# Projection stores in 8 KB runs, and a routing scatter cut in two halves

## The edit

Two things. First, Q and K halves go to one DRAM tensor `qk`, laid out by row, chunk and kind, so that a tile's store is one transfer with 8,224 bytes in a run; the one-place shift between the kinds is made by writing the staging buffer one column further, ScalarE carries the last column over, and the entries of place 0 are written from SBUF in the last chunk of a batch. V is stored in runs of 2 KB. The attention stage's loads follow the new layout, and `kmax` gets its sinusoids from `kexp` by a copy on VectorE. Second, slots are kept by lower and higher expert number: 32 scatters send the rows for the lower one in the routing stage, and 32 for the higher one are issued by GpSimd at the start of the expert stage. SyncE, which moves the blocks' inputs and outputs, runs `early` blocks of expert 0, waits for the 32, and goes on. Expert 0 is given 7 units of 128 rows at least. ScalarE and VectorE split the weights of experts 0 and 1 in the routing stage, and SyncE issues their loads.

```diff
-W = S + 8
+CW = CH + 2
 BLK = 256
-UNITS = NTOK * 2 // P + 3 * E
+UNITS = NTOK * 2 // P + 3 * E + 4
 NBLK = UNITS // 2 + E
 SCALE = 1.0 / float(DK) ** 0.5
...
-        stg = sb("stg", [P, 2, 8, CH], F16)
+        stg = sb("stg", [P, 2, 8, CW], F16)
...
-                        q = g["qs"].rearrange("k r n -> r k n")
-                        sp.dma_start(q[bass.ds(row, P), 0:4, ch * CH + 1:(ch + 1) * CH + 1],
-                                     stg[:, ht, 0:4, :]).then_inc(stored[ht], 16)
-                        o = 1 if ch == 0 else 0
-                        sp.dma_start(q[bass.ds(row, P), 4:6, ch * CH + o:(ch + 1) * CH],
-                                     stg[:, ht, 4:6, o:]).then_inc(stored[ht], 16)
-                        k = g["ks"].rearrange("k r n -> r k n")
-                        sp.dma_start(k[bass.ds(row, P), :, ch * CH:(ch + 1) * CH],
-                                     stg[:, ht, 6:8, :]).then_inc(stored[ht], 16)
+                        sp.dma_start(g["qk"][bass.ds(row, P), ch].rearrange("r k n -> r (k n)"),
+                                     stg[:, ht].rearrange("p k n -> p (k n)")).then_inc(stored[ht], 16)
+                        if ch == NCH - 1:
+                            sp.wait_ge(stored[ht], OUT * (b * NCH + 1) + OUT)
+                            with nc.allow_non_contiguous_dma(reason="place 0 is the last token"):
+                                for dst, src in ((slice(0, 4), slice(0, 4)), (slice(4, 6), slice(2, 4))):
+                                    sp.dma_start(g["qk"][bass.ds(row, P), 0, dst, 0:1], stg[:, ht, src, CH:CH + 1]
+                                                 ).then_inc(place0_in, 16)
                         sp.wait_ge(v_copied, st + 1 + 2)
-                        for i in range(2):
-                            tok = ch * CH + (2 * ht + i) * P
-                            for_quads = g["vs"].rearrange("(a t) n -> t a n", t=S)
-                            sp.dma_start(for_quads[tok:tok + P, bass.ds(b * NQ, NQ), :],
-                                         vst[:, ht, i].rearrange("p (a c) n -> p a (c n)", a=NQ)
-                                         ).then_inc(v_stored[ht], 16)
+                        tok = ch * CH + 2 * ht * P
+                        sp.dma_start(g["vs"][tok:tok + 2 * P, bass.ds(b * NQ * P, NQ * P)].rearrange("(i p) n -> p i n", p=P),
+                                     vst[:, ht].rearrange("p i c n -> p i (c n)")).then_inc(v_stored[ht], 16)
 
             for s in stored:
                 sp.wait_ge(s, OUT * (B * NCH + 1))
-            with nc.allow_non_contiguous_dma(reason="one column"):
-                q = g["qs"]
-                for dst, src in ((0, 0), (1, 1), (2, 2), (3, 3), (4, 2), (5, 3)):
-                    sp.dma_start(q[dst, :, 0:1], q[src, :, S:S + 1]).then_inc(place0_in, 16)
-            sp.wait_ge(place0_in, 6 * 16)
+            sp.wait_ge(place0_in, 4 * B * 16 + 16)
...
+            act.wait_ge(kexp_zero, 1)
             load_sinusoids(act, d, ops["kexp"], ops_in)
...
+                        act.wait_ge(stored[ht], OUT * use + OUT)
+                        if ch == 0:
+                            act.wait_ge(place0_in, 4 * 16 * b + 16)
+                        nc.scalar.activation(stg[:, ht, 0:4, 0:1], stg[:, ht, 0:4, CH:CH + 1], ACT.Copy
+                                             ).then_inc(carried, 1)
                         act.wait_ge(qk_ready, st + 1)
-                        act.wait_ge(stored[ht], OUT * use + OUT)
-                        nc.scalar.activation(stg[:, ht, 0, :], pq[:, ht, 0, :], ACT.Identity, bias=bias[:, 0, ht:ht + 1]
+                        act.wait_ge(carried, st + 1)
+                        nc.scalar.activation(stg[:, ht, 0, at_place], pq[:, ht, 0, :], ACT.Identity, bias=bias[:, 0, ht:ht + 1]
                                              ).then_inc(first_hi, 1)
-                        nc.scalar.activation(stg[:, ht, 6, :], pq[:, ht, 2, :], ACT.Copy).then_inc(first_hi, 1)
+                        nc.scalar.activation(stg[:, ht, 6, at_token], pq[:, ht, 2, :], ACT.Copy).then_inc(first_hi, 1)
                         act.wait_ge(v_ready, st + 1)
                         act.wait_ge(v_stored[ht], VOUT * use + VOUT)
                         nc.scalar.activation(vst[:, ht, :, :, 0:DK],
...
+            nc.vector.memset(ops["kexp"][0:NSPLIT], 0.0).then_inc(kexp_zero, 1)
+            nc.vector.memset(stg[:, :, :, :], 0.0).then_inc(stg_set, 1)
             nc.vector.memset(vst[:, :, :, :, :], 0.0).then_inc(vst_ready, 1)
...
-                eng.dma_start(kmax[32 * part3:32 * part3 + DK, h], g["ks"][half, bass.ds(it * 4 * DK + h * DK, DK)]
-                              ).then_inc(kmax_in[h], 16)
+                eng.dma_start(kmax[32 * part3:32 * part3 + DK, h].rearrange("r (c n) -> r c n", c=NCH),
+                              g["qk"][bass.ds(it * 4 * DK + h * DK, DK), :, 6 + half, 0:CH]).then_inc(kmax_in[h], 16)
 
         def load_kexp(eng, it, s):
 
             cols = slice(s * CH, (s + 1) * CH)
             for part3, half in ((0, 0), (1, 1), (2, 0)):
-                src = g["ks"][half, bass.ds(it * 4 * DK, 4 * DK), cols]
+                src = g["qk"][bass.ds(it * 4 * DK, 4 * DK), s, 6 + half, 0:CH]
                 eng.dma_start(kexp[32 * part3:32 * part3 + DK, :, cols], src.rearrange("(h r) n -> r h n", h=QUAD)
                              ).then_inc(kexp_in[s], 16)
             eng.dma_start(vals[:, 4 * s:4 * s + 4].rearrange("p k h d -> p k (h d)"),
-                         g["vs"][bass.ds(it * S + s * CH, CH)].rearrange("(k p) n -> p k n", p=P)
+                         g["vs"][s * CH:(s + 1) * CH, bass.ds(it * P, P)].rearrange("(k p) n -> p k n", p=P)
...
+            act.wait_ge(kmax_set, 1)
             load_kmax(act, 0, 0)
-            load_sinusoids(act, d, kmax, kmax_set)
...
+            nc.vector.tensor_copy(kmax[0:NSPLIT], kexp[0:NSPLIT]).then_inc(kmax_set, 1)
...
+def load_early(eng, bounds):
+    return eng.value_load(bounds[0:1, 3 * E:3 * E + 1], min_val=1, max_val=NBLK)
...
+            load_weights(sp, d, w, 0, 0)
+            load_weights(sp, d, w, 1, 1)
             sp.wait_ge(bounded, 1)
             limits["SP"] = load_bounds(sp, bounds)
+            limits["early"] = load_early(sp, bounds)
 
         @block.scalar
         def _(act):
-            load_weights(act, d, w, 0, 0)
-            load_weights(act, d, w, 1, 1)
             act.wait_ge(shifted, 1)
             nc.scalar.activation(expd[:, :, :], work[:, :, :], ACT.Exp).then_inc(exped, 1)
 
-            act.wait_ge(w["in"][0], 48)
-            for n in range(3):
-                last = nc.scalar.activation(w["half"][:, 0, n, 0, :], w["raw"][:, 0, n, :], ACT.Copy)
-            last.then_inc(w["high"], 1)
+            for par in range(2):
+                act.wait_ge(w["in"][par], 48)
+                for n in range(3):
+                    last = nc.scalar.activation(w["half"][:, par, n, 0, :], w["raw"][:, par, n, :], ACT.Copy)
+                last.then_inc(w["high"], 1)
...
+            link(V.tensor_scalar(need[:, 0, 0:1], need[:, 0, 0:1], 7.0, None, ALU.max))
...
-                V.tensor_copy(slots[:, k, :], slotf[:, k, :]).then_inc(placed, 1)
-                dve.wait_ge(placed, k + 2)
 
 
             for k, op in enumerate((ALU.min, ALU.max)):
                 link(V.tensor_tensor(ends[:, k, :], slotf[:, 0, :], slotf[:, 1, :], op))
-                V.tensor_copy(slots[:, 2 + k, :], ends[:, k, :]).then_inc(placed, 1)
-                dve.wait_ge(placed, k + 4)
+                V.tensor_copy(slots[:, k, :], ends[:, k, :]).then_inc(placed, 1)
+                dve.wait_ge(placed, k + 2)
...
+            aside(V.tensor_scalar(bounds[:, 3 * E:3 * E + 1], whole[:, 0:1], -2.0, None, ALU.add))
...
-            dve.wait_ge(w["high"], 1)
-            for n in range(3):
-                last = V.tensor_tensor(w["half"][:, 0, n, 1, :], w["raw"][:, 0, n, :], w["half"][:, 0, n, 0, :], ALU.subtract)
-            last.then_inc(w["low"], 1)
+            for par in range(2):
+                dve.wait_ge(w["high"], par + 1)
+                for n in range(3):
+                    last = V.tensor_tensor(w["half"][:, par, n, 1, :], w["raw"][:, par, n, :], w["half"][:, par, n, 0, :],
+                                           ALU.subtract)
+                last.then_inc(w["low"], 1)
...
-            for k in range(2):
-                pool.wait_ge(placed, k + 2)
-                for t in range(NT):
-                    pool.indirect_dma_start(out=g["xs"], out_offset=bass.IndirectOffsetOnAxis(ap=slots[:, k, t:t + 1], axis=0),
-                                            in_=x1[:, t, :], in_offset=None).then_inc(sent, 16)
+            pool.wait_ge(placed, 2)
+            for t in range(NT):
+                pool.indirect_dma_start(out=g["xs"], out_offset=bass.IndirectOffsetOnAxis(ap=slots[:, 0, t:t + 1], axis=0),
+                                        in_=x1[:, t, :], in_offset=None).then_inc(sent, 16)
```

(64 more changed lines are left out.)

## The computation

```python
def attention(x):                                    # x [2, 2048, 256], 16 heads of 16
    Q, K, V = heads(x @ Wq), heads(x @ Wk), heads(x @ Wv)
    r = sinusoids(S, dk)
    scores = (Q K^T + u K^T + rel_shift(Q r^T + v r^T)) / sqrt(dk)
    return merge(softmax(scores) @ V) @ Wo + bo
def experts(x):                                      # 8 experts, 256 -> 1024 -> 256, top 2 of 8
    probs = softmax(x @ router_w.T); keep the 2 largest as gates
    return sum over e of gate_e * (((gelu(x @ wg_e.T + wg_b_e) * (x @ w1_e.T + w1_b_e)) @ w2_e.T) + w2_b_e)
x = layernorm(x + attention(x))
x = layernorm(x + experts(x))
```

## Baseline

| what | before |
|---|---|
| median of three runs (lowest to highest) | 2737.75 us (2734.47 to 2745.13) |
| the profiled execution: its time, its span | 2736.75 us, 2734.9 us |
| busy share of the span: PE, DVE, ACT, POOL | 87%, 74%, 54%, 38% |
| ScalarE waiting for the stores of `stg`, projection stage | 47.2 us in 14 waits |
| ScalarE waiting for the stores of `vst`, projection stage | 11.8 us in 10 waits |
| stores of `stg` in the projection stage, issue to landing | 6.8 to 7.9 us (512 KB or 256 KB each) |
| DMA rate in the slices from 230 to 270 us, where zeros are stored from SBUF (4 KB a partition) | 374 to 412 GB/s |
| first expert's first matmuls; the next expert's weights begin to be split | about 2107 us; about 2188 us |
| matmuls of the experts from 2110 to 2150 us (144 in a block of 256 rows) | 350 in 40 us |
| ScalarE: last weight load issued, then the exp of the routing | 1987.8 us, 1989.09 us |

### Its profile

The page is one execution under the profiler, slowest core; times in us unless marked ns, Lnnn a source line. Parts: engine busy times, 40 slices in busy tenths (PEclk is TensorE's granted clock), DMA queues, the critical chain, the costliest instruction groups (busy, mean ns, idle before and its releaser), DMA issues. The chain is left out here.

```text
span 2734.9 us, 59197 instructions
## 1 busy us (share of the span) xinstructions
PE 2390.0 (87%) x18056; PEld 1256.4 (46%) x18056; DVE 2022.8 (74%) x4449; ACT 1472.1 (54%) x1981; POOL 1037.7 (38%) x1295
## 2 busy tenths in 40 slices
PE   5729999999999999999999999997801999999991
PEld 2313333333334334333333433332701888888881
DVE  4539998998998998998998999990640566565555
ACT  3412666666666666666666666666210444444443
POOL 5624243234234234224324323323247253222374
PEclk9855999999999999999999999999955999999995
DMA  8999212002012011011111101000143222221154
GB/s 214 220 163 332 84 28 58 16 28 58 16 28 58 16 28 52 22 27 47 27 27 41 33 25 39 23 1 23 49 156 139 79 84 84 78 80 40 34 91 136
DMA packets 184093, 190.29 MB, mean 70 GB/s; under 512 B 37528, under 2 KB 165528, under 8 KB 183704
## 3 DMA queue, kind: packets, MB, share of 16 engines
q1 hardware_dynamic: 151240, 116.37, 17.2%
q0 software_dynamic: 15696, 41.02, 4.7%
q10 hardware_dynamic: 16896, 29.63, 3.6%
HBM read 115.65 MB, written 70.90 MB: 68 GB/s over the span
## 5 line engine op out<-in xcount | busy, mean ns | idle before, releaser
L766 DVE TENSOR_REDUCE part<-mx_ps 128x1 f32<-128x512 f32 (+1 forms) x2048 | 1240.3, 651 | 125.7 <-PE mx_ps L539 99.9
L710 ACT ACTIVATE prob<-sc_ps 128x1024 f32<-128x1024 f32 x1024 | 992.0, 1021 | 464.5 <-PE sc_ps L564 275.8
L539 PE MATMUL mx_ps<-kmax,qop 96*128 96x512 f16 (+3 forms) x2400 | 709.6, 348 | 51.9 <-DMA qop<-scratch_qs 47.9
L576 PE MATMUL acc<-prob,vals 128*32 128x512 f32 x4096 | 545.5, 605 | 6.0 <-POOL prob L837 6.0
L809 POOL TENSOR_SCALAR_AFFINE_SELECT prob<-prob 128x256 f32<-128x256 f32 x256 | 104.6, 408 | 1006.6 <-ACT prob L710 1006.6
L539 PEld LDWEIGHTS mx_ps<-kmax,qop 96*128 96x128 f16 x2400 | 209.4, 97 | 595.1 <-DVE part L766 331.2
L1369 PE MATMUL gu<-xh,half 128*128 128x256 f16 (+1 forms) x3744 | 391.0, 259 | 5.8 <-DVE xh L1473 5.8
L564 PE MATMUL sc_ps<-qop,kexp 97*128 97x512 f16 (+3 forms) x1280 | 360.3, 347 | 4.0 <-ACT joint L710 0.8
L1369 PEld LDWEIGHTS gu<-xh,half 128*128 128x128 f16 x3744 | 329.2, 98 | 42.8 <-issue 8.7
L561 PE MATMUL sc_ps<-qop,kexp 97*128 97x512 f16 (+3 forms) x1152 | 328.0, 348 | 3.9 <-ACT prob L710 3.1
L1422 ACT ACTIVATE act_out<-gu,ball 128x256 f32<-128x256 f32 (+1 forms) x312 | 139.5, 447 | 299.8 <-PE gu L1369 298.6
(11 more groups left out here) (152 smaller groups left out, 2050.7 us busy)
## 6 DMA issues: line engine op xcount, KB each, us to landing
qop<-scratch_qs SPq DMA_DIRECT2D x480, 64.0 KB, 2.3
raw<-in_w ACTq DMA_DIRECT2D x16, 1024.0 KB, 10.6
scratch_xs<-zero POOLq DMA_DIRECT2D x23, 528.0 KB, 13.9
scratch_ys<-zero POOLq DMA_DIRECT2D x22, 512.0 KB, 34.4
xin<-scratch_xs SPq DMA_DIRECT2D x41, 256.0 KB, 2.7
scratch_qs<-stg SPq DMA_DIRECT2D x16, 512.0 KB, 6.8
scratch_vs<-vst SPq DMA_DIRECT2D x32, 256.0 KB, 7.5
raw<-in_wg ACTq DMA_DIRECT2D x8, 1024.0 KB, 5.1
```

Of the source, the lines that this page charges most:

```text
L539: last = nc.tensor.matmul(bank[:, col:col + width], q(cls), kmax[0:NSPLIT, h, run[0] * P:run[0] * P + width], start=True, stop=True, skip_ ...
L576: last = nc.tensor.matmul(acc[32 * h:32 * h + 32, :], vals[:, key_block(c, step), h, :], prob[:, (2 * step + h // 2) % NP, h % 2, :], star ...
L710: nc.scalar.activation(into, sc_ps[:, pair, :, :], ACT.Exp, scale=SCALE).then_inc(exped, 1)
L766: nc.vector.reduce_max(into, mx_ps[:, pos % NM, 0:width], AX).then_inc(slot_free, 1)
```

## On the chip

Faster: a run takes 2.9% less time than it did.

The changed kernel takes 2659.94 us (median of four runs, 2654.72 to 2663.12) against 2740.03 us of the kernel before (four runs, 2734.47 to 2745.13): a ratio of 0.9706, with a 95% interval of 0.9680 to 0.9732. The profiled execution took 2663.12 us, span 2661.3 us, with 90% of it busy on TensorE (before: 87%).

A forecast was written before the change was run, and what follows sets the result against it. The prediction took matmuls to fill 87% of the span and the change to act in two stretches not bound by them. From 2737.75 us it took 35 for projection and 40 for routing: about 2663 us, range 2640 to 2690.

The forecast's parts named there:

- The staging buffer sets the stage's pace: Projection: the staging buffer's write, store and reuse chain falls from 16 to near 13 us per two tiles, about 30 us less.
- the gain of this move at the stage's end: End of projection: the six column copies, 4 us to issue and 3 us to land, go: 7 us.
- Long pieces: Projection stores: as zeros in 4 KB pieces move at 374 to 412 GB/s, 1 MB should land in about 5 us, not 8.
- new memsets and the copy of the sinusoids: Projection estimate: these additions may give back 2 us of the gain.
- its rival: Attention: K in 1 KB pieces and strided V lose 11 us a turn, 88 us, about 2751 us; chance of slower 0.02.
- 32 scatters were to take 41 us off: Routing: half of the 64 scatters, 1.28 us each with nothing else working, leave the path: 41 us.
- less 4 for slower ones and for the minimum of the slots: Routing: slots by minimum come 1 us later and VectorE's longer splitting slows some scatters: 4 us back.
- The exp no longer behind six weight loads: Routing: the exp waited until ScalarE had issued six weight loads; SyncE takes them: 5 us more gained.
- The other 32: Expert 0: the remaining scatters need 41 to 55 us beside its work, which lasts some 80 us.
- stall: Expert 0: a stall of 0 to 5 us expected from the scatters issued beside it.

The follow-up runs named there:

- projection part alone: Kernel before with only the change's projection and attention edits, routing and experts as before: 2700.67 us against 2739.48 us, ratio 0.9856.
- routing part alone: Kernel before with only the change's routing, expert and last stage edits, projection and attention as before: 2696.04 us against 2739.48 us, ratio 0.9836.

## Looking back

### Why the prediction was right, and which of its steps were not

**The main cause.** Two gains that add up. Q is no longer stored as short runs at odd places (no multiples of 32 bytes), and K goes with it in the same long runs: a tile's store landed in 4.3 us, where three transfers of 6.8 to 7.9 us had kept the staging buffer, and two tiles took 12.5 us where they had taken 16. And 32 of 64 scatters left the path: from the first scatter to the last on it is 38.6 us less. With the projection part alone the kernel took 2700.67 us and with the routing part alone 2696.04 us, against 2739.48 us: 38.8 and 43.4 us. The prediction had 35 and 40, and 2663 us for the sum against a measured 2659.94.

**The staging buffer sets the stage's pace: held, with a loose sum.** The prediction took two tiles from 16 us to 13, and 30 us off the stage. The working gives less: 1.5 us a tile is 24 us over 16 tiles. The 30 comes from taking 16 tiles of 6.5 us from the whole stretch of 35 to 168 us, whose end is the issue of the column copies, 9 us after the last tile's store began (158.82). From the first tile's store to the last tile's the stage took 123.5 us before and 96.5 after: 27.0 us less. Two tiles took 12.5 us in the steady part and 17.5 once, between the two batches. There SyncE now writes the entries of place 0 from the staging buffer, and ScalarE waited 6.8 us before it used the buffer again; TensorE fell idle for 6.9 us and the granted clock of the window from 70 to 94 us was 0.79. Much of this wait is the program's own: both halves of the channels count their place-0 stores on one semaphore, and ScalarE waits for all four of them. By the semaphore events those of its own half had landed at 76.5 us; it went on at 80.92, after those of the other half, issued at 76.26. A semaphore for each half was not tried. The prediction booked only the gain of this move at the stage's end, as 7 us; that stretch gave 9.9.

**"Long pieces" was the wrong reason for the faster store.** The prediction reasoned from zeros stored in 4 KB pieces that a run of long pieces would land in 5 us rather than 8. The time came out near (4.3 us); the reason was wrong, and that part of the hit is luck. With the changed kernel's single store cut into runs of 1,280 bytes that begin on multiples of 256 bytes, the kernel took 2663.18 us; cut into runs of 1,028 bytes at odd places, 2741.21 us, and a packet took 115 ns instead of 55. V points the same way: its runs were aligned before, and going from 512 to 2,048 bytes gained nothing (2658.56 us with V stored in runs of 512 bytes, 2659.94 with 2,048). The two cut layouts also differ in the distance from row to row (4,112 and 5,120 bytes), and no run sets that apart; in the first tile of the kernel before, K's aligned packets took 73 ns in the same 2.5 us in which Q's at odd places took 151, with rows 4,096 and 4,112 bytes apart, so the odd place is the likelier cause. Whether the start or the 4-byte tail of a 1,028-byte run is at fault wasn't tried apart either. The Trainium skill, page "DMA: Bandwidth & Descriptors", section "How a descriptor splits into AXI transactions", says that reads are cut at multiples of 256 bytes, so that a descriptor that starts off them pays for bytes it doesn't use. The runs here agree in kind for writes, and by more than a partial piece of 256 bytes would cost: 115 ns for 1,028 bytes, 55 for 1,280. Its section "Specifications" says that transfers under 512 bytes are done by read-modify-write; no run here shows that. The 8,224-byte runs do not all begin on multiples of 256 bytes either, only on multiples of 32, and moved 25.4 bytes a ns. That they do well because they have two ends, where eight short runs have sixteen, is argued, not shown.

**Two gains ahead of the attention loop were not forecast.** The prediction expected new memsets and the copy of the sinusoids to give back 2 us; they gained. The first matmul came 6.4 us sooner, because ScalarE now waits for a memset before it issues the sinusoid loads, and the last weights (Wk, Wv) landed in 4.5 and 5.4 us instead of 12.2 and 12.4. Only 1.8 us of this reached the stage's first store (35.37 us before, 33.62 after): ScalarE then waited 5.1 us for the second chunk of x, and GpSimd behind it 4.0. And `kmax` gets its sinusoids by a 3.13 us copy in place of three loads in front of the key loads: from the stage's first load to its first matmul 11.7 us instead of 18.6. With both undone the first matmul of the projection was back at 20.89 us, and the first of attention came 8.9 us later than in the changed kernel.

**Attention gave back 14.9 us: not in the sum.** The prediction named this stage as its rival, for loads of K in 1 KB pieces and strided V, at 11 us for each of 8 turns. The loss was 12.8 us in the loop, nearly all at its back edges, where a turn ends and the next begins. There TensorE stands still beside a fetch of a 16 KB packet of code. In the kernel before one such packet came alone and the engine was idle for 2.5 to 2.7 us; in the changed kernel there were two, begun within 0.7 us of each other, and the idle time was 3.6 to 4.7 us. Over 42 edges of seven kernels one packet went with 2.46 to 2.84 us and two with 3.54 to 4.67. New layouts are not needed for it: with the routing part alone, and attention's loads as before, two of six edges had two packets and the loop took 4.7 us more; with V's old layout put back into the changed kernel, four of six still had two. With 100 idle instructions put into SyncE's code ahead of its projection loop, and the sinusoids and the first memset as in the kernel before, five of six edges fell to 2.5 to 3.0 us and the loop from 1466.9 to 1457.5 us. That the second packet is SyncE's code is read from this and from SyncE's own issues, which are stretched where there are two; as the second edit moved a few instructions of other engines too, it is likely, not shown. The seven first chunks of a turn carry 11.1 of the 12.8 us. 1.4 us is spread over the third chunks (51.1 us each instead of 50.9) and went away with those two edits; its cause was not looked for, nor that of 2.1 us after the loop. The Trainium skill, page "Runtime: NRT & Kernel Launch", section "Instruction fetch mechanics", says that a taken branch to code outside an engine's small buffer has to wait for a fetch by DMA, in blocks of 16 KiB. The packets of 16,384 bytes and the idle time of at least 2.46 us at every back edge that could be read agree.

**Routing: right in its terms.** 32 scatters were to take 41 us off, less 4 for slower ones and for the minimum of the slots: 38.6. The exp no longer behind six weight loads was to give 5: it came 6.7 us sooner after the router's logits, and the first scatter 5.1. The other 32 were to take 41 to 55 us beside expert 0: they took 40.7 (2024.01 to 2064.7). SyncE waited 9.2 us for them and took up its loads at 2069.74, while TensorE was busy for all 40 us from 2036 to 2076, so that no stall came, where the prediction allowed 0 to 5 us. From the logits to the end the change gave 42.9 us, 3 more than booked.

So the total was right because the misses cancelled: 3 us less in the store loop and 3 us more at its end, 9 us of gains unseen ahead of the loop with 2 us of losses that never came, 3 us more in routing, and 15 us given back in attention. That they cancelled to 1 us is luck.

### What to carry to other kernels

Before making DRAM runs long, look at where they begin and end: here runs of 1,280 bytes on multiples of 256, with the distance from row to row that goes with them, gave nearly all of the gain that runs of 8,224 bytes gave (2663.18 and 2659.94 us, against 2741.21 with 1,028 bytes). A gather or scatter that feeds several consumers in order can be cut where the first consumer's rows are complete, and the rest issued beside its work; here 32 of 64 scatters went there and TensorE stayed busy. And a large unrolled loop body can pay for its code at every back edge, here 2.5 us or more each time: when a change far away moves the loop by some us, compare the code queues at that place in both traces before blaming the data.

### What the runs showed of the hardware that was not expected

- Writes at odd places took long beside aligned ones, and the aligned ones with them. V's aligned 2,048-byte packets took 87 ns in the changed kernel and 174 ns beside 1,028-byte runs at odd places; its 512-byte packets in the kernel before took 30 ns, against 26 beside the 8,224-byte runs.
- The slowness of the odd places comes after a delay. In the first tile of the kernel before, the packets of Q, all of them at odd places, took 49 ns in the mean from 36 to 37.5 us and 128 ns from 37.5 to 39. Over the stage half of the 1,024-byte packets took 51 ns or less, and a tenth 182 ns or more. It looks like a backlog that fills and then holds up what comes behind it; that reading is argued, not shown.
- Two 16 KB packets of code begun within 1.1 us of each other take longer each: the later one 1.5 to 2.5 us, against 0.9 to 1.3 for one alone, in seven kernels, and TensorE is idle for 1.1 to 1.8 us more.
- Moving SyncE's code by 100 instructions, together with a few of other engines, was worth 9.4 us of a loop of 1467 us, with no instruction inside that loop changed.
